# Group 0 of three attentions loaded in two halves, its value projections moved between its maxima, gates laid over 128 partitions

## The edit

Group 0 is loaded in two halves of 512 tokens: SyncE issues the first after the first two jobs are stored, the second after four. The scratch in DRAM and the arenas get a chunk index for that; in B the loads of the other groups become twice as many transfers of half the size, too. Group 0's first blocks, those that need the first half alone (`FIRST_C`, 11 in A and C, 12 in B), use PSUM banks 0 and 1, the others six banks in turn. The value tiles leave the projections: three stand right after the last job, one after every second block of group 0 until the eight are done. The gates are computed as 128 partitions x 256 tokens (four quarters of 32 rows), summed within a quarter and joined by a matmul with a constant `carry`; their store comes after the second half's loads and their own loads after the store of the fifth job.

```diff
+        V_FIRST = 3
...
-                ORDER += {4: [("v", 0)], 5: [("v", 1), ("v", 2)], 6: [("v", 3)], 7: [("v", 4)], 8: [("v", 5)]}.get(n, [])
-            rest = [("v", 6), ("v", 7)]
+            FIRST_C = len([b for b in PASS1 if b[0] == 0 and b[5] < 4])
+            rest = [("v", t) for t in range(TILES)]
+            ORDER += [rest.pop(0) for _ in range(V_FIRST)]
             for b in range(len(PASS1)):
                 ORDER.append(("max", b))
-                if b % 3 == 2 and rest:
+                if b % 2 == 1 and rest:
                     ORDER.append(rest.pop(0))
...
-            p1_bank = lambda i: i % 6 if i < START else P1_RING[(i - START) % 3]
+            def p1_bank(i):
+
+                if i < FIRST_C:
+                    return i % 2
+                return (2, 3, 4, 5, 0, 1)[(i - FIRST_C) % 6] if i < START else P1_RING[(i - START) % 3]
...
                 fill_rows()
-                for n in range(FIRST):
-                    store(n)
-                wait_stored(sp, FIRST)
-                load(0)
+                for c in range(CHUNKS):
+                    for n in range(2 * c, 2 * c + 2):
+                        store(n)
+                    wait_stored(sp, 2 * c + 2)
+                    load_chunk(0, c, first_loaded[c])
+                if gates:
+                    store_gates()
                 for n in range(FIRST, len(JOBS)):
                     store(n)
+                    if n == FIRST and gates:
+                        load_gates(0)
                 load(1)
...
-                    if b == 0:
-                        pe.wait_ge(loaded[s], 16 * n_load * (g // SLOTS + 1))
+                    if g == 0 and b in (0, pl.FIRST_C):
+                        pe.wait_ge(first_loaded[1 if b else 0], 16 * n_load)
...
-                    if i == 2:
+                    if b == 0 and gates:
+                        pe.wait_ge(gates_in[s], 16 * sides * CHUNKS * (g // SLOTS + 1))
+                    if i == pl.FIRST_C:
 
                         pe.wait_ge(f_ready, len(JOBS))
...
                 def gate_sums():
...
+                    dve.wait_ge(gact, 4)
+                    dve.tensor_tensor_scan(g_cum, g_min, g_log, 0.0, ALU.add, ALU.add).then_inc(summed, 1)
+
+                def gate_split():
+
+                    dve.wait_ge(summed, 1)
+                    dve.wait_ge(carried, 1)
+                    dve.tensor_scalar(g_cum, g_cum, ps[:, V + 1, 0:1], None, ALU.add).then_inc(gate_parts, 1)
...
```

More of the change, by code:

```diff
@@ L114, in build @@
         mx = sb("mx", [P, 2, 2, TILES, GH])
-        nm = sb("nm", [P, GH, TILES])
-        nres = sb("nres", [P, GH, TILES])
+        nm = sb("nm", [P, GH * TILES])
+        nres = sb("nres", [P, GH * TILES])
         mparts_sb = sb("mparts", [P, 3 * GH * TILES], BF16)
@@ L123, in build @@
         wf = sb("wf", [P, KD, 32])
-        bf = sb("bf", [32, 1])
+        bf = sb("bf", [P, 1])
+        nbf = sb("nbf", [P, 1])
+        carry = sb("carry", [P, P])
         bqk = sb("bqk", [P, 2, KD])
@@ L289, in _ @@
                              (wf[:], io["wf"].rearrange("(k p) n -> p k n", p=P)),
-                             (bf[:], io["bf"]),
+                             *[(bf[32 * q:32 * q + 32], io["bf"]) for q in range(4)],
+                             (carry[:], io["carry"]),
                              (bqk[:].rearrange("p a b -> p (a b)"), io["bqk"]),
@@ L988, in plan @@
                     ORDER.append(("rem2", n - 1))
-                ORDER += {4: [("v", 0)], 5: [("v", 1), ("v", 2)], 6: [("v", 3)], 7: [("v", 4)], 8: [("v", 5)]}.get(n, [])
-            rest = [("v", 6), ("v", 7)]
+            FIRST_C = len([b for b in PASS1 if b[0] == 0 and b[5] < 4])
+            rest = [("v", t) for t in range(TILES)]
+            ORDER += [rest.pop(0) for _ in range(V_FIRST)]
             for b in range(len(PASS1)):
                 ORDER.append(("max", b))
-                if b % 3 == 2 and rest:
+                if b % 2 == 1 and rest:
                     ORDER.append(rest.pop(0))
             START = len(PASS1) + EARLY
-            p1_bank = lambda i: i % 6 if i < START else P1_RING[(i - START) % 3]
+            def p1_bank(i):
+                if i < FIRST_C:
+                    return i % 2
+                return (2, 3, 4, 5, 0, 1)[(i - FIRST_C) % 6] if i < START else P1_RING[(i - START) % 3]
             def p1_before(i):
-                return max(i - 2, START) if i >= START else max(i - 5, 0)
+                if i >= START:
+                    return max(i - 2, START)
+                return max((j for j in range(max(0, i - 8), i) if p1_bank(j) == p1_bank(i)), default=-1) + 1
             pl = Plan()
@@ L1033, in attention @@
             (p_ready, f_ready, r_ready, cos_ready, roped, src_ready, cast1, rem1, cast2, rem2, v_ready, v_kept,
-             z_ready, ones, gact, gdve, gstored) = (
+             z_ready, ones, gact, gdve, summed, carried, gate_parts) = (
                 sem(s) for s in ("p_ready", "f_ready", "r_ready", "cos_ready", "rope", "src_ready", "cast1", "rem1", "cast2",
-                                 "rem2", "v_ready", "v_kept", "z_ready", "ones", "gact", "gdve", "gstored"))
+                                 "rem2", "v_ready", "v_kept", "z_ready", "ones", "gact", "gdve", "summed",
+                                 "carried", "gate_parts"))
+            gstored = sem("gstored")
+            gates_in = [sem(f"gates_in{s}") for s in range(SLOTS)] if gates else None
             stored = [sem(f"stored{b}") for b in range(3)]
+            first_loaded = [sem(f"first_loaded{c}") for c in range(CHUNKS)]
             loaded = [sem(f"loaded{s}") for s in range(SLOTS)]
@@ L1044, in attention @@
             vh = v_aug[:, :, 0:heads * M].rearrange("p t (h e) -> p t h e", e=M)
-            n_load = sides * (2 * len(RUNS) + (1 if gates else 0)) if sides > 1 else NP + len(RUNS)
+            n_load = sides * 2 * len(RUNS) if sides > 1 else NP + len(RUNS)
+            pieces = CHUNKS if sides > 1 else 1
             QK, ROT, V, ACC, MISC = 2, 4, 6, 6, 7
@@ L1063, in wait_stored @@
                     eng.wait_ge(stored[b], 16 * len(range(b, jobs, 3)))
-            g_log, g_min, g_cum = (stage[0:32, i * SEQ:(i + 1) * SEQ] for i in (1, 2, 3))
-            g_rem = g_log
-            g_pt = arena_k[0:32, 8192 - 1536:8192].bitcast(BF16).rearrange("p (r n) -> p r n", r=3)
+            g_log, g_min, g_cum, g_rem = (stage[:, i * 256:(i + 1) * 256] for i in range(8, 12))
+            g_pt = arena_k[:, 8192 - 384:8192].bitcast(BF16).rearrange("p (r n) -> p r n", r=3)
             def sp(sp):
@@ L1075, in store, with load_chunk @@
                     sp.wait_ge(rem2, n + 1)
-                    sp.dma_start(parts_d[a, dt, :, :, c * CHUNK:(c + 1) * CHUNK].rearrange("r p n -> p r n"),
+                    sp.dma_start(parts_d[a, dt, c].rearrange("r p n -> p r n"),
                                  pt[n % 3]).then_inc(stored[n % 3], 16)
+                def load_chunk(g, c, landed):
+                    s, dt, h0 = g % SLOTS, g * GH // in_tile, g * GH % in_tile
+                    flat = lambda a: a.rearrange("p h t -> p (h t)")
+                    for side in range(sides):
+                        r0, at = side * rows, h0 + side * per_tile
+                        src = lambda a: parts_d[a, dt, c].rearrange("r (e h) t -> r e h t", h=in_tile)[:, :, at:at + per_tile, :]
+                        for part, (r, n) in enumerate(RUNS):
+                            if sides > 1:
+                                one = src(0)[part].rearrange("e h t -> e (h t)")
+                                sp.dma_start(flat(aug_q[r0 + r * d:r0 + (r + n) * d, s, c, :, :]),
+                                             one.unsqueeze(0).to_broadcast([n, d, per_tile * CHUNK])).then_inc(landed, 16)
+                            else:
+                                for copy in range(r, r + n):
+                                    sp.dma_start(flat(aug_q[copy * d:(copy + 1) * d, s, c, :, :]),
+                                                 src(0)[part].rearrange("e h t -> e (h t)")).then_inc(landed, 16)
+                            sp.dma_start(flat(aug_k[r0 + r * d:r0 + (r + n) * d, s, c, :, :]),
+                                         src(1)[0:n].rearrange("r e h t -> (r e) (h t)")).then_inc(landed, 16)
                 def load(g):
@@ L1082, in load @@
                         sp.wait_ge(p2_ready, 2 * len(PASS2) * (g - SLOTS + 1))
[L1083 to L1106, removed]
+                    if sides > 1:
+                        for c in range(CHUNKS):
+                            load_chunk(g, c, loaded[s])
+                        return
@@ new lines, in load, with src @@
+                    flat = lambda a: a.rearrange("p c h t -> p c (h t)")
+                    def src(a, r, n):
+                        of = parts_d[a, dt].rearrange("c r (e h) t -> r e c h t", h=in_tile)[r:r + n, :, :, h0:h0 + GH, :]
+                        return of.rearrange("r e c h t -> (r e) c (h t)")
```

(93 more changed lines are left out.)

35 lines of the change are left out of this document (15 added, 20 removed).

## The program it belongs to

```python
def _L0_attn_a_ref(x, lora_start_indices, Wq, Aq, Bq, Wk, Ak, Bk, Wv, Av, Bv, Wo, Ao, Bo):  # A: 16 heads of 16
    ...
    Q, K = (_rope(Q), _rope(K))
    scores = jnp.einsum('bhqd,bhkd->bhqk', Q, K) / jnp.sqrt(jnp.asarray(D_KV, x.dtype))
    scores = jnp.where(causal, scores, jnp.asarray(-jnp.inf, scores.dtype))
    attn = jax.nn.softmax(scores, axis=-1)
    ...
def _L0_attn_b_ref(x, Wq, Wk, Wv, Wf, bf, Wo):  # B: 32 heads of 8, with gates
    ...
    logf = jax.nn.log_sigmoid((x @ Wf.T + bf).astype(jnp.float32))
    c = jnp.cumsum(logf, axis=1).transpose(0, 2, 1)
    scores = jnp.einsum('bihd,bjhd->bhij', q, k).astype(jnp.float32) * scale
    scores = scores + c[:, :, :, None] - c[:, :, None, :]
    scores = jnp.where(causal, scores, -jnp.inf)
    p = jax.nn.softmax(scores, axis=-1)
    attn = jnp.einsum('bhij,bjhd->bihd', p.astype(v.dtype), v).reshape(B, T, D)
    return attn @ Wo.T
...
def _L1_attn_a_ref(x, W_qkv, b_qkv, W_out, b_out):  # C: 16 heads of 16, with bias
    ...
```

## Where the time went without the edit

| | |
|---|---|
| time, median of 3 runs | 2121.61 us |
| profiled execution: its time, its span | 2125.34 us, 2123.7 us |
| TensorE (PE) busy | 1799.8 us, 85% of the span |
| VectorE (DVE) busy | 1451.2 us, 68% |
| ScalarE (ACT) busy | 1050.6 us, 49% |
| maxima (`maxima`, L1438), all groups | 733.0 us in 1248 instructions |
| granted TensorE clock, mean | 0.91 of full speed |

### Its profile

One profiled execution on the slowest core, in us unless ns is written; L12 is line 12 of the kernel. 1 busy time (PEld: TensorE's weight loads), 2 busy tenths in 40 slices (PEclk: granted clock), 3 DMA queues, 4 the chain that ended last, 5 costly groups with the idle time before them and its releaser, 6 DMA issues. The chain is left out here.

```text
span 2123.7 us, 33534 instructions
## 1 busy us (share of the span) xinstructions
PE 1799.8 (85%) x12592; PEld 1003.4 (47%) x12592; DVE 1451.2 (68%) x3034; ACT 1050.6 (49%) x1824; POOL 159.6 (8%) x137
## 2 busy tenths in 40 slices
PE   7677998779998888997776799986999897899777
PEld 5533436533443663436562343753444375343646
DVE  5857845568885557838775884556889455883876
ACT  5332673326667442666353266442666733256534
POOL 0310000000000000004131000000000000001413
PEclk9877999969999996998898799996999999799898
DMA  7027101121100127000012700122100013600001
GB/s 217 15 69 120 26 2 42 39 85 36 33 18 2 42 58 117 8 1 1 1 50 70 120 15 2 42 48 85 35 27 16 2 42 81 100 2 1 1 14 37
DMA packets 51040, 91.55 MB, mean 43 GB/s; under 512 B 10228, under 2 KB 42788, under 8 KB 47044
## 3 DMA queue, kind: packets, MB, share of 16 engines
q1 hardware_dynamic: 50872, 89.35, 18.0%
HBM read 64.98 MB, written 23.56 MB: 42 GB/s over the span
## 5 line engine op out<-in xcount | busy, mean ns | idle before, releaser
L1438 DVE TENSOR_REDUCE mx<-ps 128x1 f32<-128x512 f32 (+4 forms) x1248 | 733.0, 644 | 116.0 <-PE ps L1217 83.1
L1416 ACT ACTIVATE probs<-ps 128x1024 f32<-128x1024 f32 (+3 forms) x768 | 584.2, 812 | 290.0 <-PE ps L1244 202.9
L1211 PE MATMUL ps<-arena_k,arena_q 61*128 61x512 bf16 (+7 forms) x1536 | 443.6, 361 | 60.9 <-DMA arena_k<-parts_scratch 25.7
L1238 PE MATMUL ps<-arena_q,arena_k 99*128 99x512 bf16 (+7 forms) x1536 | 365.3, 333 | 22.3 <-ACT probs L1416 10.2
L1271 PE MATMUL ps<-probs,v_aug 128*9 128x512 f32 (+7 forms) x3072 | 322.4, 492 | 0.7 <-ACT u_sb L1404 0.7
L1211 PEld LDWEIGHTS ps<-arena_k,arena_q 96*128 96x128 bf16 (+1 forms) x1536 | 130.0, 101 | 375.0 <-DVE mx L1438 253.8
L1217 PE MATMUL ps<-masks 64*128 64x128 bf16 (+5 forms) x1120 | 196.4, 246 | 0.0
L1244 PE MATMUL ps<-masks 128*128 128x128 bf16 (+2 forms) x1536 | 193.0, 212 | 0.0
L1238 PEld LDWEIGHTS ps<-arena_q,arena_k 99*128 99x128 bf16 (+1 forms) x1536 | 126.2, 97 | 136.6 <-ACT probs L1416 63.4
L669 ACT ACTIVATE sd<-var 128x1 f32<-128x1 f32 x144 | 29.3, 203 | 231.6 <-DVE var L622 231.6
L1244 PEld LDWEIGHTS ps<-masks 64*128 64x128 bf16 (+1 forms) x1536 | 117.1, 97 | 18.4 <-issue 1.8
(11 more groups left out here) (178 smaller groups left out, 2906.5 us busy)
## 6 DMA issues: line engine op xcount, KB each, us to landing
parts_scratch<-attn_tok SPq DMA_DIRECT2D x36, 384.0 KB, 2.7
arena_q<-parts_scratch SPq DMA_DIRECT2D x96, 128.0 KB, 7.3
wL_lo<-wlo_scratch SPq DMA_DIRECT2D x4, 2144.0 KB, 7.8
arena_k<-parts_scratch SPq DMA_DIRECT2D x16, 384.0 KB, 6.8
parts_scratch<-un SPq DMA_DIRECT2D x12, 384.0 KB, 3.0
arena_k<-parts_scratch SPq DMA_DIRECT2D x16, 256.0 KB, 8.5
wA<-in_wA SPq DMA_DIRECT2D x3, 1024.0 KB, 7.1
arena_q<-parts_scratch SPq DMA_DIRECT2D x32, 96.0 KB
```

The lines of the kernel that those rows point to most:

```text
L1211: mm = pe.matmul(bank[:, h, :], aug_q[r0:r0 + rows1, s, slot + h, t * P:(t + 1) * P], aug_k[r0:r0 + rows1, s, slot + h, half * CHUNK:half ...
L1238: return pe.matmul(ps[:, bank + a, 0:N], aug_k[r0:r0 + rows2, s, slot, j * P:(j + 1) * P], aug_q[r0:r0 + rows2, s, slot, q0:q0 + N], start ...
L1416: act.activation(probs[:, i % 4, :, 0:N], ps[:, b:b + 2, 0:N], ACT.Exp, scale=scale).then_inc(exp_done, 1)
L1438: dve.tensor_reduce(mx[:, g % 2, half, t, h0:h0 + per], ps[:, bank, 0:per * n].rearrange("p (h n) -> p h n", h=per), AX, ALU.max).then_inc ...
```

## Timing with the edit

The kernel needs nearly the same time, 0.5% more.

The changed kernel takes 2131.57 us (median of 7 runs) against 2121.61 us (median of 7): 1.005 times the time before, 95% interval 1.0033 to 1.0068, so 10 us slower. The profiled execution of the changed kernel is its median run, with a span of 2129.4 us; that of the kernel before had run 3.7 us over its median, so the two traces show 5.7 us of the 10.

What follows compares the result with a forecast made beforehand. VectorE was taken to set the end at each attention's head; net losses of roughly 4 us (A), 5 (C) and 0 (B) gave 2 x 9 = 18 us, hence 2140 us, range 2116 to 2158.

Steps and rivals of the forecast that it cites:

- The wait for the loads is not what held the head: Attention heads: TensorE's wait for loads, 7.17 us in B, ends before VectorE's eighth projection job, after which the maxima begin.
- The eighth job is held by the fifth job's store, behind the loads: Attention heads: the eighth job's ScalarE cast waited 7.60 us (B) and 7.72 us (C) for that store.
- The eighth job comes 2 to 3 us earlier in A and C, 8 in B: Attention heads: earlier half load frees the store 2 to 3 us sooner in A, C; B's eighth job about 8 us earlier.
- The third tile's wait puts the first scores about 1.9 us behind the eighth cast, where blocks lay ready: Head start: the third value tile needs the first kept, after the eighth cast; first scores start about 1.9 us behind it.
- Five tiles and ten blocks take 11 us of TensorE for 6 us of maxima: Group 0's first ten blocks: five tiles at 1.03 us, 2.07 after idling, ten blocks at 0.5; some 11 us against 6.
- B's gain of 8 us meets 7 of loss and the gates' round trip through DRAM, so its head stays at zero: Head of B: gain of 8 us meets 7 us of loss and the gates' round trip, net about 0.
- 8 us of loss for A, 10 for C and 0 for B: Heads, per batch row: net loss roughly 4 us in A, 5 in C, about 0 in B; each head runs twice.

## Review

### Why the forecast was right, and which of its sizes were off

The forecast was 18 us slower; the kernel became 10 us slower. The direction and the mechanism held, but the heads of the attentions, over which the forecast summed its 18 us, became 4.7 us longer.

In what follows a job is one of the eight projections of queries or keys at the start of an attention: ScalarE casts it, VectorE finishes it and SyncE stores it from one of three buffers. The head of an attention runs from the first cast to the last maximum of group 0; there are six, A, B and C in each of two rows.

**The main cause is the order of the value tiles.** Moving them alone, on the kernel before, cost 31 us (2152.52 against 2121.19). Within the changed kernel, with six banks on both sides, moving them costs 31 us as well (2134.63 against 2103.78). With the tiles and the banks in their old places the rest of the change gains: 2103.78 against 2122.4 us. With the two banks kept, putting all the tiles back gives only 7 us (2124.48 against 2131.57), because a second cost, told below, then shows; putting back the three that stand ahead of the blocks, and leaving five between them, gives 12 (2119.57).

Point by point:

- *The wait for the loads is not what held the head.* Right. TensorE's idle time before the scores of pass 1 fell by 43.8 us over the kernel (60.9 to 17.1), and the kernel became slower, since VectorE's maxima start after the eighth projection job.
- *The eighth job is held by the fifth job's store, behind the loads.* Right, before and after: in the changed kernel the eighth cast still waits for it, 2.38 us in A, 7.24 in B, 4.00 in C. Issuing that store ahead of the second half's loads (in B of the gates' store, too), and nothing else, takes the kernel from 2131.57 to 2110.2 us. The Trainium skill says in "DMA: Bandwidth & Descriptors" (section "Two DMAs through the same engine are not ordered") that a transfer which reads what an earlier one wrote must wait for the earlier one's completion before it is issued; for group 0's loads this kernel does so twice a head. The trace shows such a wait: in A SyncE had issued the second job's store by 150.00 us, and the first load stands at 152.19. In B, though, most of the delay is no such wait: the changed kernel's fifth store was ready at 420.52 us and issued at 430.28, and 6.1 of these 9.8 us went into issuing 12 loads. In A the store was issued 3.6 us later than before (164.95 against 161.38), and yet the cast that needs it began 2.5 us earlier, 3.7 us after the issue instead of 9.8: there only half the bytes of the loads were issued right ahead of it. That it was these bytes which held it is read from the trace; no run shows it alone.
- *The eighth job comes 2 to 3 us earlier in A and C, 8 in B.* Measured in row 0: 3.1, 2.1 and 9.8; 29.6 us over the six heads.
- *The third tile's wait puts the first scores about 1.9 us behind the eighth cast, where blocks lay ready.* Right in kind, but larger: the first scores started 4.2 us behind that cast in A, 4.4 in B and 5.0 in C. The time from the eighth cast to the first maximum grew from 2.7 to 5.3 us in A, 2.7 to 5.1 in B, 3.0 to 6.1 in C, 16.4 us over six heads. In C the first tile's copy is VectorE's and not ScalarE's, so there the third tile waits for VectorE's last job. The tile itself took 2.08 us, at a granted clock of 0.51 after TensorE had stood idle for 3.29 us in A. The Trainium skill, in "TensorE: Matmul & The Clock Gate" (Part 1), gives an idle engine 1.2 GHz and a busy one 2.4; the trace agrees, with 0.51 in that stretch and 1.00 in the next.
- *Five tiles and ten blocks take 11 us of TensorE for 6 us of maxima.* This term was too large. I priced a block at 0.5 us. In A the first ten blocks and five tiles ran from 172.85 to 181.07 us, 8.2 us; five tiles at about 1.06 are 5.3, so a block with its mask took some 0.3. The maxima stretched by 2.0 us in A, 4.1 in B and 2.5 in C in row 0, 17.9 us over six heads, not by 5 each. Some of C's 2.5 us is VectorE's own: three copies of values more than before between the maxima, 0.42 us each.
- *B's gain of 8 us meets 7 of loss and the gates' round trip through DRAM, so its head stays at zero.* Wrong, and the largest miss of the sum. In row 0 the gain was 9.8 and the loss 6.5; the first scores of B follow the third tile without any wait for the gates, and the head became 3.3 us shorter, in row 1 4.0. The gates do wait their turn once the eighth job or the first scores are earlier: with the fifth store ahead TensorE waited 3.91 us for them, and with the tiles and the banks put back in the changed kernel 8.39.
- *What the forecast left out.* B's later groups take 28.35 us each instead of 28.03, 3.8 us over the kernel. All six profiled kernels with the change's layout have 28.32 to 28.36, the kernel before and the one with only its values moved 28.03 to 28.04. The negation of the maxima, now two instructions in a chain that TensorE waits for, shows 0.2 of these 0.3 us in the trace; no run took it out alone, so this cause is not shown.

By attention, over both rows, the forecast had 8 us of loss for A, 10 for C and 0 for B. Measured were 4.8 and 7.1 of loss for A and C and 7.3 of gain for B, unrounded 4.7 of loss in all. That the kernel came out 10 us slower, and so nearer to the forecast, owes 3.8 us to B's later groups, which the forecast did not have: that part is luck. Heads and groups make 8.5 of the 10; the rest is not accounted for.

**The two banks are a second cost, hidden while the tiles are moved.** With the tiles moved, six banks in place of two gave nothing (2134.63 against 2131.57). With the tiles back, two banks cost 20.7 us (2124.48 against 2103.78): TensorE filled both banks, stood idle for 5.71 us until VectorE came to the first maximum, ran the next 5.5 us at a granted clock of 0.51 (all this in A), and so did not get ahead of VectorE again until the first blocks were through. With six banks the 38 maxima of A ran in one stretch of 21.73 us, as before the change.

**What the half loads are worth by themselves stays open.** They came with the new gates and SyncE's new order; together they give 18.6 us when the value tiles and the banks are left as they were, most of it in B (7.3 and 7.9 us a head), where the gate sums no longer stand in the projections. In A and C, which have no gates, the heads are then 2.7 and 1.4 us shorter than before, so the loads in halves with their new order do not lose time there.

### What to carry to other kernels

Before a wait is removed, ask what the engine that sets the end is doing meanwhile: here TensorE's wait for the loads stood out, and VectorE, which had to finish another job first, would not have used an earlier start. Work that fills gaps of one engine is free only as long as it stays in those gaps; put behind the last job it also takes on every wait that the other engines' program order brings, here a copy that stands behind the eighth cast. And a buffer that lets a fast engine run ahead is worth most just before the slow engine starts: here, with two banks, the fast one stopped for 5.71 us and started again at half clock. Last, where one engine issues all transfers in order, look at what it issues ahead of a store that others wait for: here moving one store forward gave 21 us.

### What was not expected

Reordering one transfer of each head on SyncE, the fifth job's store, was worth 21 us of 2131.57, more than the whole change had lost and more than the 15 expected before that run.

Going from six banks to two cost nothing or 20.7 us, depending only on where eight value tiles stood; neither the bank edit alone (3 us slower) nor the value edit alone (7 us faster) shows the 28 us that they give together (2131.57 to 2103.78).
